# Attention with maxima brought into rows, scores three batches ahead, and a second feed-forward product with tokens on partitions

**Profiler page.** The page is one execution under the profiler, slowest core; times in us unless marked ns, Lnnn a source line. Parts: engine busy times, 40 slices in busy tenths (PEclk is TensorE's granted clock), DMA queues, the critical chain, the costliest instruction groups (busy, mean ns, idle before and its releaser), DMA issues.

```text
span 292.0 us, 6762 instructions
## 1 busy us (share of the span) xinstructions
PE 242.0 (83%) x2448; PEld 149.1 (51%) x2448; DVE 195.0 (67%) x484; ACT 156.4 (54%) x230; POOL 94.9 (33%) x88
## 2 busy tenths in 40 slices
PE   3865988889997998898999899889885978787964
PEld 2553445446554455444644555545454755565742
DVE  7404456755756646675585665776867999999973
ACT  7331355544565464654556446454567756676730
POOL 6781001101100110110110011470205877777771
PEclk9997799999999999999999999999998699999995
DMA  5225032014005003202301200300000001111112
GB/s 126 60 74 173 19 85 81 2 47 136 2 34 142 4 21 88 70 6 71 103 0 36 74 0 25 88 2 0 2 2 0 0 2 36 36 36 36 36 38 72
DMA packets 19464, 13.62 MB, mean 47 GB/s; under 512 B 3048, under 2 KB 17272, under 8 KB 19448
## 3 DMA queue, kind: packets, MB, share of 16 engines
q1 hardware_dynamic: 19016, 13.21, 16.5%
q10 hardware_dynamic: 432, 0.20, 0.3%
HBM read 4.88 MB, written 2.10 MB: 24 GB/s over the span
## 4 chain that ended last, share of the span: by engine, by line
PE 49%; DVE 14%; ACT 13%; issue 9%; POOL 8%; SPq 4%; DMA 2%; DVEq 1%; ACTq 0%; POOLq 0%
PE ps_k L604 12%; PE ps_k L610 11%; ACT probs L501 11%; PE ps_o L619 6%; PE ps_q L596 5%; DVE pair_sum L969 4%; POOL rms L429 3%; PE ps_p L583 3%; PE ps_p L588 3%; PE ps_p L580 3%; PE ps_o L626 2%; DVE neg_max L800 2%; POOL k_rows L419 2%; DVE xs L1011 2%; SPq L296 2%
## 5 line engine op out<-in xcount | busy, mean ns | idle before, releaser
L800 DVE TENSOR_REDUCE neg_max<-ps_q 128x8 bf16<-128x960 f32 x64 | 73.8, 1153 | 28.4 <-PE ps_q L596 28.3
L501 ACT ACTIVATE probs<-ps_k,exp_bias_quad 120x1024 f32<-120x1024 f32 x64 | 70.7, 1112 | 15.3 <-PE ps_k L610 15.3
L604 PE MATMUL ps_k<-q_diag,k_all 32*120 32x512 f32 x256 | 36.3, 636 | 14.1 <-ACT probs L501 14.1
L619 PEld LDWEIGHTS ps_o<-probs,v_blocks 120*32 120x32 f32 x1024 | 24.3, 109 | 40.0 <-issue 35.8
L619 PE MATMUL ps_o<-probs,v_blocks 120*32 120x128 f32 x1024 | 41.4, 279 | 2.1 <-DVE att L812 1.4
L809 DVE RECIPROCAL inv_den<-ps_o 128x16 f32<-128x16 f32 x33 | 8.5, 258 | 50.6 <-PE ps_o L626 50.6
L519 ACT ACTIVATE att_t<-ps_o 128x256 f32<-128x256 f32 x32 | 12.3, 384 | 55.7 <-PE ps_o L619 55.7
L361 POOL TENSOR_TENSOR rstd<-var_eps,minus_half 128x4 f32<-128x4 f32 x8 | 8.2, 1020 | 101.4 <-DVE var_eps L791 101.2
L419 POOL TENSOR_TENSOR k_rows<-act_h,k_rows 128x512 fp32r<-128x512 f32 x24 | 33.9, 1440 | 16.5 <-DVE k_rows L964 16.5
L610 PE MATMUL ps_k<-ident_b,neg_max 128*120 128x128 bf16 x512 | 36.4, 225 | 0.3 <-DVE neg_max L800 0.3
L596 PE MATMUL ps_q<-k_rows,q_pairs 64*128 64x480 f32 x128 | 31.5, 488 | 5.9 <-DMA q_diag<-q_all 3.4
(11 more groups left out here) (135 smaller groups left out, 365.1 us busy)
## 6 DMA issues: line engine op xcount, KB each, us to landing
xs<-in_x SPq DMA_DIRECT2D x8, 256.0 KB, 3.6
q_pairs<-q_all SPq DMA_DIRECT2D x16, 128.0 KB, 2.3
q_diag<-q_all SPq DMA_DIRECT2D x32, 64.0 KB, 1.9
context_in<-in_ctx SPq DMA_DIRECT2D x8, 240.0 KB, 4.1
k_rows<-k_all SPq DMA_DIRECT2D x64, 30.0 KB
out<-xs SPq DMA_DIRECT2D x7, 256.0 KB, 2.3
k_rows<-masked_row SPq DMA_DIRECT2D x16, 15.0 KB
wu_raw<-in_L_ffn_w_up SPq DMA_DIRECT2D x1, 256.0 KB, 3.2
```

The lines of the kernel that those rows point to most:

```text
L501: act.activation(probs[:, 2 * u:2 * u + 2].rearrange("p r n s -> p (r n s)"), ps_k[0:KV, u * 1024:(u + 1) * 1024], ACT.Exp, bias=exp_bias_ ...
L604: pe.matmul(k_bank[r][0:KV], k_all[par][rows, b * KV:(b + 1) * KV], q_diag[par][rows, :, b * S:(b + 1) * S], start=True, stop=False)
L619: mm = pe.matmul(ps_o[32 * j:32 * j + 32, u * S:(u + 1) * S], v_blocks[par][:, b, h, :], probs[:, h // R, h % R, :], start=(a == 0), stop= ...
L800: dve.tensor_reduce(neg_max[:, b % 2, 8 * u:8 * u + 8].rearrange("p (r n) -> p r n", r=2), ps_q[:].rearrange("p (r c) -> p r c", r=2)[:, : ...
```

**Old kernel.**

| What | Value |
|---|---|
| Time, median of 3 runs (range) | 293.51 us (292.42 to 294.56) |
| The profiled execution: its time, its span | 293.84 us, 292.0 us |
| Busy share of the span: PE, PEld, DVE, ACT, POOL | 83%, 51%, 67%, 54%, 33% |
| Chain that ended last, by engine | PE 49%, DVE 14%, ACT 13%, issue 9%, POOL 8%, SPq 4%, DMA 2% |
| First score product (L596) starts | 24.47 us |
| DMA issues on SP between the keys (k_all, ended 12.74 us) and the last q_diag | 12.76 to 22.42 us |
| 235 to 280 us (feed-forward): busy PE, DVE, ACT, POOL | 36.02, 41.85, 31.88, 35.98 us |

**Task.**

```python
def _L0_xattn_ref(query, key, value, mask, Wq, bq, Wk, bk, Wv, bv):
    ...
    scores = jnp.einsum('bhqd,bhkd->bhqk', Q, K) / scale
    scores = jnp.where(mask == 0, -jnp.inf, scores)
    attn = jax.nn.softmax(scores, axis=-1)
    out = jnp.einsum('bhqk,bhkd->bhqd', attn, V)
    ...
def _L0_ffn_ref(x, w_up, w_down):
    ...   # _ternary_linear: x / rms(x), times the ternary weights
    h = jax.nn.gelu(_ternary_linear(x, w_up), approximate=False)
    return _ternary_linear(h, w_down)
x = x + jnp.tanh(g_xattn[0]) * _L0_xattn_ref(_layernorm(x, axis=-1), ctx_1024, ctx_1024, ...)
x = x + jnp.tanh(g_ffn[0]) * _L0_ffn_ref(_layernorm(x, axis=-1), L0_ffn_w_up, L0_ffn_w_down)
```

**Change tried.** The main loop keeps one order of work per batch on TensorE: scores by key and shift of the next batch, then scores by query three batches ahead, then the products of the present one. The maxima are turned into rows (`turn_maxima`, four products into 32 rows each, and a copy by ScalarE), and the shift uses four rows of them and a small selector (`row_of`) in each of the four row groups. `probs`, `neg_max`, `y_hi` and `y_lo` have two buffers. The second feed-forward product has tokens on partitions and is in plain fp32: the gelu output is the stationary operand, `tanh_g` is folded into the weights, and the high and low parts (DVE copies, POOL subtractions), `ffn_t` and the turn back are gone. In the start, the key weights and keys come first, part of the spreads go out on ScalarE's queue, and each spread has its own semaphore.

```diff
-            def shift(b, u):
-                for r in (2 * u, 2 * u + 1):
-                    for n in range(R):
-                        mm = pe.matmul(k_bank[r][0:KV, n * S:(n + 1) * S],
-                                       neg_max[:, b % 2, R * r + n:R * r + n + 1].to_broadcast([S, KV]),
-                                       ident_b[:], start=False, stop=(n == R - 1))
+            def turn_maxima(b):
+
+                for r in range(R):
+                    mm = pe.matmul(turned_max[32 * r:32 * r + 32], neg_max[b % 2][:, r, :], ident_b[:], start=True, stop=True)
+                return mm
+
+            def shift():
+                for n in range(R):
+                    for r in range(R):
+                        rows = slice(32 * r, 32 * r + R)
+                        mm = pe.matmul(k_bank[r][0:KV, n * S:(n + 1) * S], row_of[rows, n, :], max_rows[rows, :],
+                                       start=False, stop=(n == R - 1))
                 mm.then_inc(st_ps, 1)
...
+                    pe.wait_ge(exp_ok, EXP0 + PAIRS * (t + 1))
+                    if more[1]:
+                        if b == 3:
+                            diag_of_quad(pars[1], k + par + 1)
+                        by_key((b + 1) % NB, pars[1])
+                        pe.wait_ge(maxrows_ok, t + 2)
+                        shift()
+                    if more[2]:
+                        pe.wait_ge(max_ok, PAIRS * (t + 3))
+                    if more[3] and b in early_query:
+                        if b == 1:
+                            first_of_quad(pars[3], k + par + 1)
+                        by_query((b + 3) % NB, pars[3], 0)
...
+                    turn_back(t)
+                    if b in before_products and ahead >= 2:
+                        next_task(before_products[b], q + 2, k + 1, par)
...
+                    if more[3] and b not in early_query:
...
+                        by_query((b + 3) % NB, pars[3], 0)
                     pe.wait_ge(att_ok, t + 1)
...
+                    for u in range(PAIRS):
+                        mm = products(b, par, u)
+                    if more[2]:
+                        mm = turn_maxima(b + 2)
+                    mm.then_inc(o_ps, 1)
+                    if b in after_products and ahead >= 2:
+                        next_task(after_products[b], q + 2, k + 1, par)
+                    if more[3]:
...
+                        pe.wait_ge(max_ok, PAIRS * (t + 3) + 1)
+                        by_query((b + 3) % NB, pars[3], 1)
```

ScalarE in the loop, the second product, and VectorE's end of a stage:

```diff
+            def maxima_to_rows():
+                act.activation(max_rows[:], turned_max, ACT.Copy).then_inc(maxrows_ok, 1)
...
+                    act.wait_ge(st_ps, t + 1)
...
+                        if u == 0 and more and late == 0:
+                            evacuate(XT, q + 2, par, ps_p[:])
+                    if more and late == 1:
+                        act.wait_ge(diag_ok[1 - par], 16 * R * (k + par + 1))
+                        evacuate(QP, q + 2, par, ps_p[:])
+                    if more and late == 2:
+                        evacuate(KP, q + 2, par, ps_p[:])
...
+                    out_of_bank(t)
+                    if ahead or b < 3:
+                        maxima_to_rows()
+                    if more and late == 0:
+                        evacuate(CT, q + 2, par, ps_p[:])
+                    if more and late == 3:
+                        evacuate(VP, q + 1, 1 - par, ps_p[:])
...
+            def down(q, par, n):
+
+                pe.wait_ge(gelu_ok, GELU0 + FC * (q + 1))
+                pe.wait_ge(res_ok, RES0 + NB * (q - 1) + 2 * (n + 1))
+                for b in (2 * n, 2 * n + 1):
+                    for c in range(FC):
+                        mm = pe.matmul(ps_q[:, n * 512 + (b % 2) * D:n * 512 + (b % 2 + 1) * D],
+                                       act_h[par][:, c, b * S:(b + 1) * S], wd_t[:, c, :],
+                                       start=(c == 0), stop=(c == FC - 1))
                 mm.then_inc(down_ps, 1)
...
             def stage(k, par, ahead):
                 q = 2 * k + par
                 if ahead:
-                    up(q + 1)
+                    up(q + 1, 1 - par)
                 if ahead == 2:
                     turn_y(q + 2)
-                down(q, par, last=(ahead == 0))
-                turn_out(q)
+                down(q, par, 0)
+                sum_squares(q, par)
+                down(q, par, 1)
...
+                    if b % 2 == 0:
+                        dve.wait_ge(down_ps, 2 * q + b // 2 + 1)
+                    dve.scalar_tensor_tensor(out=xs[:, q * NB + b + 1, :],
+                                             in0=ps_q[:, (b // 2) * 512 + (b % 2) * D:(b // 2) * 512 + (b % 2 + 1) * D],
                                              scalar=rms_inv[:, b:b + 1], in1=xs[:, q * NB + b + 1, :],
                                              op0=ALU.mult, op1=ALU.add).then_inc(res_ok, 1)
```

The start (SP's and ScalarE's queues) and GpSimd's clears of the second buffers:

```diff
+        def spread_pairs(eng, par):
+            for u in range(PAIRS):
+                eng.dma_start(q_pairs[par][0::2, u, :].bitcast(F32), q_all[64 * u:64 * u + 64, :]) \
+                    .then_inc(first_ok[par], 16)
+
+        def spread_diag(eng, par, blocks=range(R)):
+            for n in blocks:
+                eng.dma_start(q_diag[par][n::R, n, :], q_all[n::R, :]).then_inc(diag_ok[par], 16)
...
             spread_mask(0, 0)
-            spread_q(0, 0)
+            spread_keys(0, 0, 0)
+            spread_keys(0, 0, 1)
+            sp.wait_ge(q_ok, 1)
+            spread_diag(sp, 0, (2, 3))
...
+            sp.wait_ge(pad_ok[1], 2)
+            spread_mask(1, 1)
...
+            pool.wait_ge(xn_ok, 3 * NB)
+            pool.memset(k_rows[1][:].bitcast(F32), 0.0).then_inc(pad_ok[1], 1)
+            pool.memset(q_pairs[1][:].bitcast(F32), 1.0).then_inc(pad_ok[1], 1)
+            pool.memset(v_blocks[1][:], 0.0).then_inc(vzero_ok, 1)
+            pool.memset(q_diag[1][:], 0.0).then_inc(pad_ok[1], 1)
...
+                if (task, q) == (QP, 0):
+                    act.wait_ge(pad_ok[0], 3)
+                    act.wait_ge(q_ok, 1)
+                    spread_pairs(act, 0)
+                    spread_diag(act, 0, (0, 1))
```

More of the change, by code:

```diff
@@ L23 @@
 FC = F // 128
-FS = 3
 LN_EPS = 1e-5
@@ L160, in flamingo_kernel @@
         vones_ok = sem("vones_ok")
-        pad_ok = sem("pad_ok")
+        pad_ok = [sem(f"pad_ok{p}") for p in range(2)]
         tanh_ok = sem("tanh_ok")
@@ L335, in _ @@
-            quads(sp, step)
+                if ahead >= 4:
+                    sp.wait_ge(xt_ps, q + 3)
+                    load_x(q + 4, ld_x_late[par])
+                if ahead >= 3:
+                    sp.wait_ge(ct_ps, q + 2)
+                    load_context(q + 3, 1 - par)
+                if ahead >= 2:
+                    sp.wait_ge(q_ok, q + 3)
+                    spread_pairs(sp, par)
+                    spread_keys(q + 2, par, 0)
+                    spread_mask(q + 2, par)
+                    spread_keys(q + 2, par, 1)
+                    spread_diag(sp, par)
@@ L409, in step @@
                     roots(1 - ahead)
[L410 to L422, removed]
+                if ahead >= 3:
+                    deviations(q + 3)
+                    add_bias(q + 3)
+            quads_deep(pool, step)
             roots(2)
-            low_parts(1, 1)
             def stage(k, par, ahead):
@@ L498, in step @@
                         act.wait_ge(bquad_ok, q + 1)
+                    act.wait_ge(st_ps, t + 1)
+                    late = (b - 1) % NB
+                    more = ahead >= (2 if b else 1)
                     for u in range(PAIRS):
-                        act.wait_ge(st_ps, PAIRS * t + u + 1)
-                        act.activation(probs[:, 2 * u:2 * u + 2].rearrange("p r n s -> p (r n s)"),
+                        act.activation(probs[b % 2][:, 2 * u:2 * u + 2].rearrange("p r n s -> p (r n s)"),
@@ L510, in step @@
-                        if ahead == 0 and (b, u) == (3, 0):
-                            for n, (dst, bank) in enumerate(((wu_t[:], ps_p[:]),
-                                                             (wd_t[:].rearrange("p c d -> p (c d)"), down_bank))):
-                                act.wait_ge(ternt_ps, n + 1)
-                                act.activation(dst, bank, ACT.Copy).then_inc(ternt_ok, 1)
+                        if u == 0 and more and late == 0:
+                            evacuate(XT, q + 2, par, ps_p[:])
@@ new lines, in step @@
+                    if more and late == 1:
[3 more added lines that the diff above has]
+                        evacuate(KP, q + 2, par, ps_p[:])
+                    if ahead == 0 and b == 0:
+                        act.wait_ge(ternt_ps, 1)
+                        act.activation(wu_t[:], ps_p[:], ACT.Copy).then_inc(ternt_ok, 1)
+                    if ahead == 0 and b == 1:
+                        act.wait_ge(ternt_ps, 2)
```

(137 more changed lines are left out.)

532 lines of the change are left out of this document (253 added, 279 removed).

**Predicted.** TensorE was taken to bound the attention loop and, after the change, the feed-forward quads. Savings of 29 us (attention), 6 (quads), 5 (start) and 4 (way over and tail) sum to 44 us: 250 us (237 to 264).

**Effect.** New time over old: 0.8305, so faster.

The changed kernel takes 0.8305 of the time before (95% interval 0.8239 to 0.8371): 247.54 us, median of four runs (242.99 to 251.41 us), against 293.24 us. Two of the four (250.8 and 251.4 us) were disturbed, with a mean granted clock of 0.95 in place of 0.98, and the ratio leaves them out. The profiled execution took 244.28 us, so the traces compare 292.0 with 242.5 us of span.

What follows compares the result with a forecast made beforehand.

Steps and rivals of the forecast that it cites:

- TensorE sets the pace, and its work shrinks by 0.45 us a batch: Attention loop: TensorE busy 5.4 of 6.0 us a batch; shift 1.10 to about 0.5 us, turning maxima adds 0.15.
- Maxima taken ahead fill the wait of 0.47 us for the exponentials: Attention loop: maxima three batches ahead fill TensorE's 0.47 us wait, as exponentials, scores by key and shift stay near 4.3 us.
- 0.9 us a batch in all, 29 us: Attention loop: a batch falls from 6.0 to about 5.1 us, saving 29 us over 32 batches.
- A feed-forward quad falls from 8.05 to 7.3 us since copies and subtractions leave VectorE and GpSimd and TensorE binds: Feed-forward loop: VectorE, busy 93%, gives way to TensorE as the limit; 6 us less over eight quads.
- The start ends 5 us sooner: Kernel start: two queues share ten microseconds of issues, so it ends some 5 us sooner.
- The way over to the feed-forward part and the tail save 4 us: Between attention and feed-forward, and at the end: without copy and turn back, about 4 us saved.
- The way to a slower kernel: Attention loop: ScalarE's 3.7 us and TensorE's 2.2 run serially; with stalls and 8.4 us quads, about 300 us; slower: chance 0.03.

**Why the prediction was right, and where its terms were off.**

The prediction was 250 us (237 to 264); the runs that the ratio compares took 243 and 244 us, and 292 to 295 us before. **The main cause is the attention loop: a batch takes 4.65 us on TensorE where it took 6.03 us. 0.60 us of that is the shift in rows and 0.78 us the new order of the loop, with exponentials in two buffers.** With the old shift put back in the new loop the kernel took 0.9013 of the time before instead of 0.8305, about 21 us more, and 5.25 us a batch.

- *TensorE sets the pace, and its work shrinks by 0.45 us a batch.* Right in kind: TensorE holds 76% of the chain. In the new loop the old shift takes 0.99 us, from its start to the next group's; the shift in rows and the turning of the maxima take 0.40 and 0.17 us, which is 0.42 us less. (The forecast counted the old shift at 1.10 us, its busy time, which overlaps with its neighbours.) Missed were 0.22 us around it, which were lost again when the old shift was put back: scores by key and products each became 0.11 us longer. In the trace the first weight loads of the shift in rows start 0.53 us into the scores by key, in row groups of 32 as these are; those of the old shift start only when the scores are through.
- *Maxima taken ahead fill the wait of 0.47 us for the exponentials.* Right in its outcome: the scores by key waited 14.1 us in 30 batches and now 0.0 us. But the second buffer for the exponentials, which the forecast does not name, is what permits it. With one buffer and the same order and work, the kernel took 348.7 us, 1.19 of the time before: TensorE waits 1.6 us at a time, and its granted clock falls to 0.50 in places; a batch that ran at the full clock took 6.46 us. What the maxima three batches ahead add by themselves was not tried.
- *0.9 us a batch in all, 29 us.* The term that was mis-sized most: 1.38 us a batch in mid-loop; 39.2 us from first to last exponential. The shift gave 0.60 us for 0.45, the new order 0.78 us for 0.47. By start-to-start times most of the 0.78 us is the wait (0.45 us), the products with the values (0.20 us) and the projections (0.13 us). The forecast had nothing for products in one block instead of two, which leave their 32-column tiles once less. One full-width product put between the halves of the block cost 0.56 us a batch, 0.32 us beyond itself; the turning of the maxima, which stands in 32-column tiles, cost nothing more when it was moved to that place. The Trainium skill says in "TensorEngine Tiling (Array Packing)", Key Properties, that TensorE is drained by a change of the tiling mode, though not by a change of tile alone; these two runs agree, with 0.32 us and with nothing. Why the projections became shorter was not tried.
- *A feed-forward quad falls from 8.05 to 7.3 us since copies and subtractions leave VectorE and GpSimd and TensorE binds.* Right in kind, and too small: 6.76 us, with TensorE busy without a gap. From start to start, the first product took 1.94 us (forecast 1.9), the turn of y 0.44 (0.65), the sums of squares 0.82 (0.7) and the second product 3.56 (4). The forecast does not say why the subtractions cost so much: beside them VectorE's sums of squares took 1.36 us each on average, and without them 0.68 us. With subtractions on GpSimd put back alone, their result unused, the sums took 1.60 us, and the quads that ran at the full clock 8.2 and 8.3 us.
- *The start ends 5 us sooner.* Half of that: the first exponential comes 2.5 us sooner. The first scores start 3.8 us sooner (20.67 us for 24.47), but 1.35 us are lost from there to the first exponential, which now waits for both halves of the maxima, their turning and the copy. The issues of the spreads moved to ScalarE's queue, and ScalarE does nothing else meanwhile. In the changed kernel's timeline below, the values and then the context wait behind four issues, and TensorE waits 2.95 us for the context. The second batch's exponentials start at 33.11 us, 7.5 us behind the first (8.5 us before). No run changed this; it is read from the trace.

```profile
14.01 1.36 ACTq L279 DMA_DIRECT2D q_pairs<-q_all  x2
...
15.41 1.26 ACTq L284 DMA_DIRECT2D q_diag<-q_all  x2
...
16.77 0.60 ACT L489 ACTIVATE v_blocks<-ps_k 120x512 f32<-120x512 f32 x1 [2.84 <-issue]
...
17.88 1.07 PE L633 MATMUL ps_p<-context_t,w_t 128*128 128x480 f32 x2 [2.95 <-ACT context_t L476]
```

- *The way over to the feed-forward part and the tail save 4 us.* Wrong for the way over: from the last batch's first exponential to the first gelu 9.9 us pass instead of 5.3. The last batches' turn back now lies a batch later, behind the load of the gelu table (1.28 us). Also, both kernels have a stretch of some 7 us at half clock here. Before, it began 4.1 us after the first gelu (219.75 us); now it begins 5.4 us ahead of it (182.70 us), so part of the 4.6 us has only moved over from the next stage. Not tried in a run of its own. The tail, from the last quad's first gelu to the end, took 15.1 us instead of 17.1. Together 2.6 us were lost where 4 us were to be saved.

The stretch in the kernel before, then in the changed one (us, then PE, PEld, DVE, ACT, POOL busy, granted clock, DMA share, GB/s):

```profile
223.90:230.60 6.70, 5.53 (x15) 4.09 (x15) 6.33 (x18) 3.70 (x7) 5.91 (x5) 0.50 0.00 0
...
177.30:184.10 6.80, 5.18 (x40) 3.80 (x41) 1.75 (x8) 2.31 (x6) 0.00 (x0) 0.50 0.01 2
```

- *The way to a slower kernel (ScalarE and TensorE one after the other, 5.9 us a batch, about 300 us)* did not come about, because ScalarE's exponentials run beside TensorE's other work. The run with one buffer shows that the loop is that bad and worse without it: 6.46 us for a batch at the full clock, 7.87 us on average.

That the total came out near the forecast is in part luck. In the traces the kernel gained 49.5 us where 44 us were forecast: 10.2 us more than forecast in the attention loop and 4.5 us more between the first and the last quad's gelu stood against 2.5 us at the start and 6.6 us on the way over and the tail that did not come.

**What to carry to other kernels.**

Where one engine is busy nearly all the time, price a reordering by the time from each group's start to the next one's start, not by the groups' own durations: here groups in tiles of the same shape overlapped, and a full-width product between two of them cost 0.32 us beyond itself. When a loop's gain rests on overlap, find the one buffer that permits it; here a second buffer for the exponentials decided between 0.83 and 1.19 of the old time, the loss of clock included. Before counting a helper engine's work as free, look at what the other engines' instructions take while it runs; here sums on VectorE took 1.60 us instead of 0.68.

**What the runs showed of the hardware that was not expected.**

- VectorE's sum of two 128x512 fp32 arrays took 0.68 us alone and 1.60 us while GpSimd subtracted arrays of that size; in the same run a third such sum, with GpSimd idle, took 0.69 us. The Trainium skill ("SBUF — State Buffer", Who interferes with whom) says that a VectorE instruction with two inputs from SBUF contends with a GpSimd instruction that reads SBUF; the trace agrees, with 0.68 and 1.60 us.
- Waits of about 1.6 us for the exponentials in batch after batch were followed by stretches at half clock: 0.73 on average from 60 to 200 us in the run with one buffer for the exponentials. The changed kernel's loop, without such waits, had 1.00, and so had the loop before, with waits of 0.2 to 0.8 us for the exponentials.
- A shift over 4 rows in each of the four row groups takes 0.40 us from its start to the next group's, with sixteen weight loads, where sixteen products over 128 rows take 0.94 to 0.99 us.
